# Transposed attention scores as two planes in the halves of the array, issued two heads at a time

**Trace summary.** How to read it: one execution, slowest core, us unless ns; L and a number is a source line. 1 busy time by engine, 2 the same in 40 slices (tenths; PEclk the granted TensorE clock), 3 DMA queues, 4 the chain that set the end, 5 groups by cost and what they waited for, 6 DMA issues and landing times. The chain is left out here.

```text
span 1111.2 us, 16494 instructions
## 1 busy us (share of the span) xinstructions
PE 909.6 (82%) x5190; PEld 286.3 (26%) x5190; DVE 817.3 (74%) x1314; ACT 685.8 (62%) x1416; POOL 557.3 (50%) x729
## 2 busy tenths in 40 slices
PE   5557999999999999999999999999987543644565
PEld 3311222222222222222222222222221322433332
DVE  5787888889889988988998898898851351222157
ACT  5714777777787777778777777877876301232213
POOL 6780020124356555635645563574567666266635
PEclk9967999999999999999999999999999666668889
DMA  5893332011342221223222222000132000620097
GB/s 139 259 252 69 105 95 62 16 37 43 75 124 86 89 94 41 54 57 93 83 85 88 53 59 48 7 7 14 47 115 87 9 2 3 179 70 21 20 401 280
DMA packets 110717, 96.35 MB, mean 87 GB/s; under 512 B 51486, under 2 KB 86592, under 8 KB 109222
## 3 DMA queue, kind: packets, MB, share of 16 engines
q1 hardware_dynamic: 93382, 88.12, 26.6%
q0 software_dynamic: 14336, 4.25, 1.8%
q10 hardware_dynamic: 2912, 2.93, 1.3%
HBM read 49.36 MB, written 65.24 MB: 103 GB/s over the span
## 5 line engine op out<-in xcount | busy, mean ns | idle before, releaser
L318 DVE TENSOR_REDUCE half_max<-s_pair 128x2 f32<-128x1024 f32 x512 | 601.8, 1217 | 78.1 <-PE s_pair L307 74.6
L1472 ACT ACTIVATE probs<-st_bank 128x512 f32<-128x512 f32 x1024 | 544.0, 603 | 171.8 <-PE st_bank L1568 159.0
L1334 POOL DMA_INDIRECT table<-rows,keys_i x256 | 255.4, 998 | 181.7 <-PE pv_bank L1577 68.9
L1568 PE MATMUL st_bank<-q_stack,k_stacks 98*128 98x512 bf16 (+1 forms) x1024 | 324.5, 388 | 13.7 <-ACT probs L1472 5.4
L1577 PE MATMUL pv_bank<-probs,values 128*9 128x512 f32 x2048 | 268.5, 596 | 3.1 <-ACT unit_out L1407 2.8
L307 PE MATMUL s_pair<-k_stacks,q_stack 64*128 64x512 bf16 x1024 | 202.5, 395 | 28.4 <-DVE half_max L318 26.0
L307 PEld LDWEIGHTS s_pair<-k_stacks,q_stack 64*128 64x128 bf16 x1024 | 49.3, 93 | 344.0 <-issue 197.5
L1568 PEld LDWEIGHTS st_bank<-q_stack,k_stacks 98*128 98x128 bf16 (+1 forms) x1024 | 77.7, 97 | 173.4 <-issue 85.8
L1786 POOL DMA_INDIRECT results<-out,ids x64 | 62.2, 972 | 51.4 <-ACT out L1848 32.7
L1223 POOL CAST shift<-minus_max 128x16 bf16<-128x16 f32 x32 | 6.5, 202 | 101.6 <-DVE minus_max L324 101.5
L1819 DVE TENSOR_TENSOR h<-s_pair,gsig 128x256 f32<-128x256 f32 x16 | 6.8, 425 | 65.0 <-issue 36.3
(11 more groups left out here) (270 smaller groups left out, 882.2 us busy)
## 6 DMA issues: line engine op xcount, KB each, us to landing
results<-zeros SPq DMA_DIRECT2D x8, 2048.0 KB
table<-blank SPq DMA_DIRECT2D x8, 772.0 KB, 6.3
probs<-table SPq DMA_DIRECT2D x16, 386.0 KB
q_stack<-q_image SPq DMA_DIRECT2D x96, 64.0 KB
k_stacks<-k_image SPq DMA_DIRECT2D x96, 64.0 KB
k_image<-k_piece SPq DMA_DIRECT2D x16, 256.0 KB, 3.3
table<-rows,keys_i POOLq DMA_INDIRECT x256
k_stacks<-results SPq DMA_DIRECT2D x2, 2048.0 KB, 17.2
```

The lines of the kernel that those rows point to most:

```text
L318: nc.vector.tensor_reduce(halves[:, h:HG:SIDE_HEADS, tile, half], stacks.s_pair[slot % S_SLOTS][:].rearrange("p (s k) -> p s k", s=SIDES), ...
L1334: pool.indirect_dma_start(out=table, out_offset=bass.IndirectOffsetOnAxis(ap=keys_i[c % 2][:, pick:pick + 1], axis=0), in_=rows[c % 2][:, ...
L1472: A.activation(probs[:, s % P_SLOTS, :], st_bank[at % ST_BANKS][:], ACT.Exp).then_inc(bank_free, 1)
L1568: M(bank(at)[:], k_stack[g][own, tile // PER, h, tile % PER * P:(tile % PER + 1) * P], q_stack[g][own, half, h, :], start=True, stop=True) ...
```

**Old kernel.**

| What | Value |
| --- | --- |
| Device time, median of 3 | 1089.45 us (1088.73 to 1093.62) |
| Span of the profiled execution | 1111.2 us |
| TensorE matmul busy | 909.6 us (82%) |
| VectorE busy | 817.3 us (74%) |
| ScalarE busy | 685.8 us (62%) |
| GpSimd busy | 557.3 us (50%) |

**Reference program.**

```python
x = x + layernorm(attention(layernorm(x)))      # x: [4, 1024, 128], 16 heads of 8
x = x + layernorm(moe(layernorm(x)))            # 64 experts, 8 of them per token, and a shared one
# in the attention:
xn = layernorm(x) * ln_g + ln_b
q, k, v = split_heads(xn @ w_qkv + b_qkv)
scores = einsum('bhqd,bhkd->bhqk', q, k) * hd ** -0.5
bias = (relative_sinusoidal(t, hd) @ w_rel)[i - j + t - 1]
out = einsum('bhqk,bhkd->bhqd', softmax(scores + bias), v) @ w_out + b_out
```

**Patch.** A head's stack of rows becomes two planes of 64 rows or fewer in the same half of the array: the main rows (64) and the rest rows (34). `scores_pair` replaces `scores_t`: at each even step it waits for the banks of two steps, then issues four matmuls, the main plane of a head in the lower half and of one in the upper half, then the two rest planes, which add to the same two banks. The heads of a tile are taken in the order 0, 2, 1, 3. The loads, the constant rows and the row scores address the planes instead of the old rows, and some steps at which other matmuls are issued move by one, to odd steps.

```diff
-MAIN_AT = (0, HALF_ROWS)
-REST_AT = (HALF_ROWS, 0)
-SHIFT_AT = tuple(r + 2 * REST_ROWS for r in REST_AT)
-STACK_ROWS = (SHIFT_AT[0] + SHIFT_ROWS, P)
+SIDE_AT = (0, HALF_ROWS)
+SHIFT_AT = tuple(r + 2 * REST_ROWS for r in SIDE_AT)
+REST_HALF_ROWS = 2 * REST_ROWS + SHIFT_ROWS
+MAIN_PLANE, REST_PLANE = 0, 1
+HEAD_OF = (0, 2, 1, 3)
...
+def in_plane(plane):
+    return slice(SIDE_HEADS * plane, SIDE_HEADS * (plane + 1))
...
-J_UOUT, J_BO = 4, 10
+J_UOUT, J_BO = 5, 11
...
-RING_AT = {"y": (0, 28), "xf": (1, 28), "logits": (1, 31), "ranks": (3, 4)}
+RING_AT = {"y": (0, 29), "xf": (1, 29), "logits": (1, 31), "ranks": (3, 5)}
...
-    return (22, 20)[n] if n < 2 else 18
+    return (23, 21)[n] if n < 2 else 19
...
-            def scores_t(s):
+            def scores_pair(s):
                 n, j = s // STEPS, s % STEPS
                 _, half, g = unit_of(n)
-                tile, h = j // HG, j % HG
-                own = slice(0, STACK_ROWS[h // SIDE_HEADS])
+                tile, h = j // HG, j % HG // SIDES
                 if j == 0:
                     pe.wait_ge(shift_in, (n + 1) * PUT)
-                at = place["step", s]
-                M(bank(at)[:], k_stack[g][own, tile // PER, h, tile % PER * P:(tile % PER + 1) * P],
-                  q_stack[g][own, half, h, :], start=True, stop=True).then_inc(bank_ready, 1)
+                to = [bank(place["step", s + side]) for side in range(SIDES)]
+                for plane, rows in ((MAIN_PLANE, HALF_ROWS), (REST_PLANE, REST_HALF_ROWS)):
+                    column = SIDE_HEADS * plane + h
+                    for side in range(SIDES):
+                        own = slice(SIDE_AT[side], SIDE_AT[side] + rows)
+                        mm = M(to[side][:], k_stack[g][own, tile // PER, column, tile % PER * P:(tile % PER + 1) * P],
+                               q_stack[g][own, half, column, :], start=(plane == MAIN_PLANE), stop=(plane == REST_PLANE))
+                        if plane == REST_PLANE:
+                            mm.then_inc(bank_ready, 1)
...
-                           probs[:, (s + h) % P_SLOTS, :], start=(tile == 0), stop=(tile == TILES_T - 1),
+                           probs[:, (s + HEAD_OF.index(h)) % P_SLOTS, :], start=(tile == 0), stop=(tile == TILES_T - 1),
...
-                    scores_t(n * STEPS + j)
+                    if j % SIDES == 0:
+                        scores_pair(n * STEPS + j)
```

More of the change, by code:

```diff
@@ L56 @@
 HALF_ROWS = 2 * MAIN_ROWS
-MAIN_AT = (0, HALF_ROWS)
-REST_AT = (HALF_ROWS, 0)
-SHIFT_AT = tuple(r + 2 * REST_ROWS for r in REST_AT)
-STACK_ROWS = (SHIFT_AT[0] + SHIFT_ROWS, P)
-GAP_AT = SHIFT_AT[1]
+SIDE_AT = (0, HALF_ROWS)
[3 more added lines that the diff above has]
+HEAD_OF = (0, 2, 1, 3)
 Q_PLACE = (1, 2, 0)
 K_PLACES = 4
+def in_plane(plane):
+    return slice(SIDE_HEADS * plane, SIDE_HEADS * (plane + 1))
 def Q_PLACED(side, bias=False):
-    main, rest = MAIN_AT[side] + bias * MAIN_ROWS, REST_AT[side] + bias * REST_ROWS
-    return (main, slice(1, 3)), (main + 2 * HD, slice(1, 3)), (rest, slice(0, 2))
+    main, rest = SIDE_AT[side] + bias * MAIN_ROWS, SIDE_AT[side] + bias * REST_ROWS
+    return (MAIN_PLANE, main, slice(1, 3)), (MAIN_PLANE, main + 2 * HD, slice(1, 3)), (REST_PLANE, rest, slice(0, 2))
 def K_PLACED(side, bias=False):
-    main, rest = MAIN_AT[side] + bias * MAIN_ROWS, REST_AT[side] + bias * REST_ROWS
-    return (main, slice(0, 2)), (main + 2 * HD, slice(1, 3)), (rest, slice(2, 4))
+    main, rest = SIDE_AT[side] + bias * MAIN_ROWS, SIDE_AT[side] + bias * REST_ROWS
+    return (MAIN_PLANE, main, slice(0, 2)), (MAIN_PLANE, main + 2 * HD, slice(1, 3)), (REST_PLANE, rest, slice(2, 4))
 def wait_apart(engine, registers, met, *waits):
@@ L216, in __init__ @@
         sem = lambda name: ctx.enter_context(nc.semaphore(name))
-        self.q = [sb(f"q_stack{g}", [P, 2, HG, CHUNK], BF16) for g in range(GROUPS)]
-        self.k_all = sb("k_stacks", [P, GROUPS, 2, HG, CHUNK], BF16)
+        self.q = [sb(f"q_stack{g}", [P, 2, 2 * SIDE_HEADS, CHUNK], BF16) for g in range(GROUPS)]
+        self.k_all = sb("k_stacks", [P, GROUPS, 2, 2 * SIDE_HEADS, CHUNK], BF16)
         self.k = [self.k_all[:, g] for g in range(GROUPS)]
@@ L233, in __init__ @@
         self.s_ready, self.max_done, self.row_max_done = sem("s_ready"), sem("max_done"), sem("row_max_done")
-        self.gaps_done, self.ones_done = sem("gaps_done"), sem("ones_done")
+        self.ones_done = sem("ones_done")
         self.no_rows_done, self.ident16_done = sem("no_rows_done"), sem("ident16_done")
@@ L240, in load_side @@
     chunks = slice(2 * b, 2 * b + 2)
-    mine = slice(SIDE_HEADS * side, SIDE_HEADS * (side + 1))
     heads = slice(HG * g + SIDE_HEADS * side, HG * g + SIDE_HEADS * (side + 1))
     for stack, image, placed in ((stacks.q[g], q_image, Q_PLACED), (stacks.k[g], k_image, K_PLACED)):
-        for r, places in placed(side):
-            engine.dma_start(stack[r:r + 2 * HD, :, mine, :].rearrange("r c h i -> r c (h i)"),
+        for plane, r, places in placed(side):
+            engine.dma_start(stack[r:r + 2 * HD, :, in_plane(plane), :].rearrange("r c h i -> r c (h i)"),
                              image[chunks, places, :, heads, :].rearrange("c u d h i -> (u d) c (h i)")).then_inc(stacks.loaded[g], 16)
@@ L259, with plane_of @@
 LOAD = 16 * (6 * SIDES + 1)
-def side_of(stack, row, rows, side):
-    return stack[row:row + rows, :, SIDE_HEADS * side:SIDE_HEADS * (side + 1), :].rearrange("r c h i -> r c (h i)")
+def plane_of(stack, row, rows, plane):
+    return stack[row:row + rows, :, in_plane(plane), :].rearrange("r c h i -> r c (h i)")
 def load_bias_queries(engine, stacks, bias_q_image, g, side):
     heads = slice(HG * g + SIDE_HEADS * side, HG * g + SIDE_HEADS * (side + 1))
-    for r, places in Q_PLACED(side, bias=True):
-        engine.dma_start(side_of(stacks.q[g], r, 2 * HD, side),
+    for plane, r, places in Q_PLACED(side, bias=True):
+        engine.dma_start(plane_of(stacks.q[g], r, 2 * HD, plane),
                          bias_q_image[:, places, :, heads, :].rearrange("c u e h i -> (u e) c (h i)")).then_inc(stacks.bias_rows_in[g], 16)
 def load_bias_keys(engine, stacks, bias_k_image, side):
-    for r, places in K_PLACED(side, bias=True):
+    for plane, r, places in K_PLACED(side, bias=True):
         for c in range(2):
-            engine.dma_start(stacks.k[0][r:r + 2 * HD, c, SIDE_HEADS * side:SIDE_HEADS * (side + 1), :],
+            engine.dma_start(stacks.k[0][r:r + 2 * HD, c, in_plane(plane), :],
                              bias_k_image[c, places].rearrange("u e (o i) -> (u e) o i", o=1).to_broadcast([2 * HD, SIDE_HEADS, CHUNK])).then_inc(stacks.bias_rows_in[0], 16)
 def copy_bias_keys(engine, stacks, g, side):
-    for r, rows in ((MAIN_AT[side] + MAIN_ROWS, MAIN_ROWS), (REST_AT[side] + REST_ROWS, REST_ROWS)):
-        engine.dma_start(side_of(stacks.k[g], r, rows, side), side_of(stacks.k[0], r, rows, side)).then_inc(stacks.bias_rows_in[g], 16)
+    for plane, r, rows in ((MAIN_PLANE, SIDE_AT[side] + MAIN_ROWS, MAIN_ROWS), (REST_PLANE, SIDE_AT[side] + REST_ROWS, REST_ROWS)):
+        engine.dma_start(plane_of(stacks.k[g], r, rows, plane), plane_of(stacks.k[0], r, rows, plane)).then_inc(stacks.bias_rows_in[g], 16)
 LOAD_BIAS = (16 * 9 * SIDES,) + (16 * 5 * SIDES,) * (GROUPS - 1)
@@ L305, in row_scores @@
     for side in range(SIDES):
-        own, head = slice(MAIN_AT[side], MAIN_AT[side] + HALF_ROWS), SIDE_HEADS * side + h
+        own, head = slice(SIDE_AT[side], SIDE_AT[side] + HALF_ROWS), SIDE_HEADS * MAIN_PLANE + h
         mm = nc.tensor.matmul(stacks.s_pair[slot % S_SLOTS][:, side * CHUNK:(side + 1) * CHUNK],
@@ L490, in fill_rows @@
             def fill_rows(g):
[L492 to L496, removed]
+                for side in range(SIDES):
+                    G.memset(stacks.k[g][SHIFT_AT[side]:SHIFT_AT[side] + SHIFT_ROWS, :, in_plane(REST_PLANE), :], 1.0).then_inc(stacks.ones_done, 1)
+                    pool.wait_ge(stacks.ones_done, SIDES * g + side + 1)
             def inverse(c):
@@ L836, in put_shift @@
                     r, first = SHIFT_AT[side] + p, (p * SIDES + side) * SIDE_HEADS * PER
-                    sp.dma_start(q_stack[g][r:r + 1, half, SIDE_HEADS * side:SIDE_HEADS * (side + 1)].rearrange("o h i -> o (h i)"),
+                    sp.dma_start(q_stack[g][r:r + 1, half, in_plane(REST_PLANE)].rearrange("o h i -> o (h i)"),
                                  shiftT[first:first + SIDE_HEADS * PER, :]).then_inc(shift_in, 16)
@@ L1643, in _ @@
                 row_scores(pe, nc, stacks, slot)
-            pe.wait_ge(stacks.ones_done, GROUPS)
-            pe.wait_ge(stacks.gaps_done, 2 * GROUPS)
+            pe.wait_ge(stacks.ones_done, SIDES * GROUPS)
             for n in range(ALL_UNITS):
```

**After the run.** The kernel now needs 7.0% more time.

The changed kernel takes 1168.13 us (median of 4 runs, 1166.18 to 1169.25) against 1090.35 us for the kernel before in the same comparison: 1.070 times as long, 95% interval 1.068 to 1.073. It is 78 us slower. The span of the profiled execution is 1167.4 us.

What follows compares the result with a forecast made beforehand. TensorE set the attention's pace; the change turns its saving into a bank wait. Rounds of 3.05 us undisturbed plus about 0.1, 3.14 against 2.98, times 256 give +42 us: 1131 us, range 1078 to 1172.

Steps and rivals of the forecast that it cites:

- a wait for a PSUM bank: Attention steps: with three banks the second pair waits for the first pair's first bank, 1.34 us after the first pair's start.
- The saving: TensorE in the attention: four of five changes between whole array and halves go, about 0.43 us of a round.
- the chain: Undisturbed attention round of four steps: 1.34 + 0.43 + 0.10 + 0.97 + 0.21, about 3.05 us against 2.70.
- the pauses: Attention rounds: of 0.28 us lost to other work and pauses, about 0.1 remains, giving 3.14 us a round.
- The strongest way to the other side: Attention: exponentials return the bank earlier, round falls to VectorE's about 2.8 us, 1043 us; faster by over 0.5%: 0.17.

**Why the prediction was right on the direction and too low on the size.**

The kernel before took 1090.35 us in this comparison, the changed one 1168.13 us. The forecast was 1131 us, with a range of 1078 to 1172: slower, as it came, but with 41 us where 78 were measured.

**The cause, as forecast: a wait for a PSUM bank.** TensorE now issues two heads' transposed scores as a pair, and waits for both banks first. With three banks, one of them is still held by the pair before, until ScalarE has read it. In the changed kernel TensorE stands idle for 87.4 us in the 550 us from 250 to 800 us ahead of the pairs, each time until an exponential ends; before, it stood there for 5.8 us in the same stretch, 2.0 of them until an exponential ended. Two kernels show that this is the cause. Both compute the row scores for one half of the array alone, which frees a bank: with three banks for the steps that kernel takes 1167.81 us, as if nothing had been left out; with the freed bank as a fourth one it takes 1065.68 us, and the idle time ahead of the steps is 1.2 us. One bank is worth 102 us, more than all that the change lost.

**The saving, smaller than forecast, and as forecast no gain.** The prediction read from the trace that about 0.1 us is paid at each change between whole array and halves, and that four of the five changes in a round of four steps would go, 0.43 us. Three go: between row scores and steps twice, and back once. The change to and from the column strips of the values stays, and the second pair still takes 0.54 us up to them. The first two steps take 0.43 us instead of 0.54 and row scores 0.23 instead of 0.32, some 0.3 us a round, if the second row scores, behind which TensorE waits, save as much. The miscount did no harm, as the forecast sum charges 0.10 us for the change to the values. TensorE's busy time falls from 909.6 to 863.0 us. The Trainium skill, page "TensorEngine Tiling (Array Packing)", section "Tiling Modes", says that changing the tiling mode drains TensorE while separate tiles run in parallel; the rows agree as far as they show it, with about 0.1 us at each change that went and none between row scores and planes. But that time was not on the path that now sets the end. The same page, under "Performance Considerations", warns that tiling speeds up TensorE and not the emptying of PSUM; here the exponential stayed at 0.60 us, and the round turned on it.

**The larger mis-sized term: the chain.** The prediction put the undisturbed round at 3.05 us: 0.21 for row scores, 1.34 from the first pair to the second, 0.53 for the second pair and the change of tiling, 0.97 for values. Measured in one such round: 0.23, 1.37, 0.54 and 0.98, together 3.12 us. Each term was 0.01 to 0.03 short; 0.07 x 256 rounds is 18 us. The largest part is the start of the second pair: 0.14 us from the end of the exponential to its first matmul, where about 0.1 had been allowed without a row that shows it. (The parts of the 1.34 were 0.21, 0.39, 0.03, 0.60 and 0.1, which is 1.33.)

**The other mis-sized term: the pauses.** The prediction let the mean round lie 0.09 us above the undisturbed one, since the pauses of before (0.28 us a round) would vanish in the new wait and in VectorE's greater slack. The mean round of the changed kernel is 3.25 us, 0.13 us above 3.12. That is 0.045 us more than forecast (before rounding), another 11 us over 256 rounds. So the pauses did shrink, but to half and not to a third; with the pairing alone, 0.15 us of them stayed. The two mis-sized terms together took the mean round's growth from the forecast 0.16 us to 0.28 us, which is 71 us over 256 rounds. About 5 us more, which the prediction had no term for, are lost in the first 14 us of the attention, where the granted clock stayed at 1.2 GHz for longer.

**The pair against the planes.** With the pairing alone, in whole-array steps, the kernel took 1117.32 us, 27 us above the kernel before. So 51 of the 78 us belong to the planes, though they are the cheaper array work. A head is complete 0.20 us later, and the exponential and the bank that follow are later by as much; another 0.09 us between exponential and second pair is made up for by row scores that are 0.09 us shorter. The mean round is 3.25 us against 3.07, which is 46 us over 256 rounds, and the other 5 us are those of the start. That planes are slow on the array is ruled out: with a fourth bank they are the faster form.

**The strongest way to the other side** was that the wait would nearly vanish and VectorE would set the pace, at 1043 us. With a fourth bank this came about, at 1065.68 us (with half of the row scores left out): a round of 2.88 us, where 2.8 had been put, with VectorE busy 93% of it. The wait didn't vanish by itself, but the reading of what would follow was right in kind. The whole-array steps with four banks took 1079.44 us, so the planes are worth 14 us there.

**What to carry to other kernels.**

Before issuing work in larger groups, count the buffers that it rotates through: here a group of two in a ring of three made an overlapped producer and consumer wait for each other, and the trace before already had most terms of that loop. Cheaper work on the busiest engine can be lost if it comes with a later first result: here TensorE's busy time fell by 47 us, but a head was complete 0.20 us later, and the rounds of the planes took 46 us more than those with the pairing alone. A buffer more, tried on both versions, shows which of them the ring holds back: it was worth 102 us to the pairs and 11 us to the single steps (with half of the row scores left out in both).

**What the runs showed of the hardware that was not expected.**

TensorE's granted clock rose later in the changed kernel. Busy times and granted clock of the first 14 us of the attention, before and after (the clock stands behind POOL's busy time):

```profile
92.00:106.00 14.00, 13.43 (x68) 2.69 (x70) 10.74 (x10) 9.88 (x19) 0.00 (x0) 0.84 0.11 19
```

```profile
92.00:106.00 14.00, 11.86 (x50) 1.97 (x50) 6.13 (x5) 6.51 (x12) 0.00 (x0) 0.50 0.31 42
```

Before, the mean is 0.84: the clock is granted at 0.50 (1.2 GHz) from 92 to 96 us and at 0.98, nearly all of it 2.4 GHz, from 96 to 106 us. After, it is 0.50 throughout, and 1.00 only from 108 us on; TensorE is busy 11.86 of the 14 us instead of 13.43, and ScalarE gets 12 instructions done instead of 19. From the start of the first exponential to that of the 17th it takes 16.9 us instead of 11.9. These 5 us are the rest of the 76 us by which the attention grew, as the rounds account for 71.

One might think that the new pauses in TensorE's work held the clock down. The other runs don't bear that out. With the pairing alone, which waits for both banks too, TensorE was busy 12.82 of the same 14 us at a granted clock of 0.96, and the 17th exponential came after 12.0 us. In the kernel before with a fourth bank it was busy 13.75 us, and the clock was 0.60. So the time at which the clock rises differs between these kernels, and the runs don't show why, nor how much of the 5 us it makes up.
